# Expert results scattered to token order, shared weights loaded in the norm, and a BF16 inversion

**Profile.** How to read it: one execution, slowest core, us unless ns; L and a number is a source line. 1 busy time by engine, 2 the same in 40 slices (tenths; PEclk the granted TensorE clock), 3 DMA queues, 4 the chain that set the end, 5 groups by cost and what they waited for, 6 DMA issues and landing times. The chain is left out here.

```text
span 2035.0 us, 43168 instructions
## 1 busy us (share of the span) xinstructions
PE 1624.1 (80%) x15006; PEld 1326.3 (65%) x15006; DVE 1294.4 (64%) x3086; ACT 1019.9 (50%) x2524; POOL 910.8 (45%) x788
## 2 busy tenths in 40 slices
PE   1899998359966997038999999999999546999940
PEld 1777776347756997026777777777777436999940
DVE  3577777646672885556565666556665464888865
ACT  1677775232212654035666566666566223777720
POOL 1555552110002553536445655455653104777743
PEclk9899999579986999559999999999999856999975
DMA  2100000120004674310000000000000014666722
GB/s 65 33 26 19 26 26 3 32 77 1 0 0 134 194 215 120 93 66 16 9 9 9 9 9 16 9 9 9 9 9 2 1 32 169 213 224 231 228 59 69
DMA packets 72556, 126.23 MB, mean 62 GB/s; under 512 B 16894, under 2 KB 52458, under 8 KB 67242
## 3 DMA queue, kind: packets, MB, share of 16 engines
q1 hardware_dynamic: 54890, 63.07, 10.3%
q0 software_dynamic: 17472, 60.60, 9.7%
HBM read 108.95 MB, written 14.64 MB: 61 GB/s over the span
## 5 line engine op out<-in xcount | busy, mean ns | idle before, releaser
L1146 DVE CUSTOM_DVE_ANT_0 L_xattn_wq<-attn_psS,attn_off 100x361 f32<-100x361 f32 x256 | 135.3, 529 | 223.0 <-PE attn_psS L1005 222.9
L1093 ACT ACTIVATE L_xattn_wo<-L_xattn_wq,attn_least 100x361 f32<-100x361 f32 x256 | 153.0, 598 | 135.2 <-DVE attn_least L1146 134.6
L1272 POOL TENSOR_TENSOR attn_rms<-attn_rms,minus_half 128x16 f32<-128x16 f32 (+1 forms) x64 | 186.6, 2916 | 5.3
L1941 DVE TENSOR_TENSOR experts_hid_low<-experts_whole,experts_hid_high 128x256 fp32r<-128x256 f32 (+1 forms) x224 | 162.2, 724 | 31.5 <-ACT experts_hid_high L1885 28.5
L679 ACT ACTIVATE attn_probs<-attn_masked,attn_least 100x361 f32<-100x361 f32 x256 | 151.5, 594 | 22.3 <-DVE attn_least L726 14.4
L732 DVE COPY attn_probsT<-attn_psT 128x300 f32<-128x300 f32 x224 | 96.1, 464 | 54.4 <-PE attn_psT L590 54.4
L726 DVE CUSTOM_DVE_ANT_0 attn_masked<-attn_psS,attn_off 100x361 f32<-100x361 f32 x256 | 120.9, 524 | 11.4 <-PE attn_psS L580 11.4
L1011 PEld LDWEIGHTS attn_psT<-identity,L_xattn_wo 100*128 100x128 f32 (+1 forms) x768 | 80.8, 151 | 68.8 <-issue 65.7
L1152 DVE COPY attn_probsT<-attn_psT 128x300 f32<-128x300 f32 x256 | 119.1, 465 | 1.3 <-PE attn_psT L1011 1.2
L1751 POOL DMA_INDIRECT experts_xs<-rows_dram,tokens x72 | 82.3, 1143 | 78.9 <-issue 48.7
L1131 DVE TENSOR_REDUCE attn_sums<-L_xattn_wq 128x8 f32<-128x512 f32 (+2 forms) x128 | 85.0, 673 | 51.0 <-ACT L_xattn_wq L1067 51.0
(11 more groups left out here) (359 smaller groups left out, 5570.8 us busy)
## 6 DMA issues: line engine op xcount, KB each, us to landing
experts_ew_raw<-in_L_ffn_ew_dram SPq DMA_DIRECT2D x48, 512.0 KB, 7.4
attn_ctx_raw<-in_ctx_dram SPq DMA_DIRECT2D x32, 361.0 KB, 3.1
results_dram<-experts_ys SPq DMA_DIRECT2D x20, 256.0 KB
results_dram<-experts_ys SPq DMA_DIRECT2D x16, 250.0 KB
rows_dram<-x_normed SPq DMA_DIRECT2D x2, 1600.0 KB
shared_w<-in_L_ffn_sw_dram SPq DMA_DIRECT2D x6, 512.0 KB, 6.4
x_tokens<-in_x_dram SPq DMA_DIRECT2D x1, 1600.0 KB
out_dram<-x_tokens SPq DMA_DIRECT2D x4, 400.0 KB
```

Source lines behind the costliest of these rows:

```text
L1093: nc.scalar.activation(probs[:, i % 4, :], masked[:, i % 2, :], ACT.Exp, bias=least[:, h:h + 1], scale=-1.0, accum_out=total[:, h:h + 1]). ...
L1146: nc.vector.tensor_tensor_reduce(masked[:, i % 2, :], psS[i % 2][0:S, 0:KEYS], off[:, b % 2, :], 1.0, 3e38, ALU.add, ALU.min, least[:, h:h ...
L1272: pool.tensor_tensor(rms[0:rows, t, :], rms[0:rows, t, :], core.half[0:rows, 0:HEADS], ALU.pow).then_inc(rms_ready, 1)
L1941: v.tensor_tensor(hid[n % 2][1][:, f, :], whole[:, m % 4, :], hid[n % 2][0][:, f, :].bitcast(F32), ALU.subtract).then_inc(split, 1)
```

**Timings so far.**

| what | value |
|---|---|
| median of 3 runs | 2042.22 us (2040.14 to 2042.31) |
| the profiled execution, its own time | 2036.8 us |
| its span | 2035.0 us |
| TensorE busy | 1624.1 us (80%) |
| VectorE busy | 1294.4 us (64%) |
| ScalarE busy | 1019.9 us (50%) |
| GpSimd busy | 910.8 us (45%) |
| GpSimd busy from 1640 to 1960 us (layer 1 routing and experts) | 187.20 of 320 us |
| TensorE busy in the two combinations, 803 to 859 and 1960 to 2035 us | 0 us |

**Computes.**

```python
# layer 0 feed-forward
_, topi = jax.lax.top_k(scores, 2)
def per_expert(gid, w1, w3, w2):
    ...
    vals, idx = jax.lax.top_k(wm, capacity)
    xs = flat[idx]
    y = _swiglu(xs, w1, w3, w2) * jnp.where(valid, vals, 0.0)[:, None]
    return (idx, y)
out = jnp.zeros_like(flat).at[idxs.reshape(-1)].add(ys.reshape(-1, Dx))
out = out + shared.mean(0)
# layer 1 feed-forward
for e in range(8):
    cw = jnp.sum(jnp.where(topk_idx == e, topk_w, 0.0), axis=-1)
    y = jax.nn.gelu(flat @ w1[e].T + b1[e], approximate=False) @ w2[e].T + b2[e]
    out = out + y * cw[:, None]
return _layernorm(out.reshape(b, s, h) + hidden_states, ln_w, ln_b)
```

**Modification.** Four things change. The inversion yields, beside the token of a slot, the destination of its result (token plus 1,600 for the second choice; a spare row for an empty slot), in BF16 one-hots with tile and row as two columns. The experts phase scatters results to that destination by indirect transfers on GpSimd, each waiting for the one before; the combination reads plainly through the sync queue. The layer 0 result buffer is cleared during the first norm. The shared weights load during the norm instead of behind the ranking's exchange through DRAM, which moves into the shared phase, whose loops are unrolled.

```diff
+    def clear_results(self, sync):
+        sync.dma_start(self.result0[0:2 * N].rearrange("(r p) d -> p r d", p=P), spread(self.zeros[:], 2 * N // P)).then_inc(self.cleared, 16)
 # inversion
-                v.tensor_tensor(hot_lo[:], spread(lo_row[:, 0:LO], 2 * B), bcast(lo, LO), ALU.is_equal).then_inc(hot_ready, 1)
+                    v.tensor_tensor(hot_lo[:, half, :], spread(lo_row[:, 0:LO], B), bcast(lo[:, half], LO), ALU.is_equal).then_inc(lo_ready, 1)
...
-                step.then(v.tensor_copy(tokens[0:LO, 0:HI], psI[0:LO, 0:HI]))
+                step.then(v.tensor_copy(tile, psI[0:LO, 0:HI]))
+                step.then(v.scalar_tensor_tensor(row, tile, float(S), psI[0:LO, HI:2 * HI], ALU.mult, ALU.add))
...
+                step.then(v.scalar_tensor_tensor(dests[0:LO, 0:HI], row, -float(S), empty, ALU.add, ALU.add))
...
-                    last = nc.tensor.matmul(psI[0:LO, 0:HI], hot_lo[:, j, :], hot_hi[:, j, :], start=j == 0, stop=j == 2 * B - 1)
+                    pe.wait_ge(lo_ready, j // B + 1)
+                    last = nc.tensor.matmul(psI[0:LO, 0:2 * HI], hot_lo[:, j, :], hot_ts[:, j].rearrange("p a h -> p (a h)"),
+                                            start=j == 0, stop=j == 2 * B - 1)
 # experts
-                    sync.dma_start(result[n * SL:(n + 1) * SL, :].rearrange("(h p) d -> p h d", p=HALF), ys[n % 2][:]).then_inc(y_out[n % 2], 16)
+                def store(n, h):
+                    pool.wait_ge(y_taken, n + 1)
+                    if 2 * n + h > 0:
+                        pool.wait_ge(y_out, 16 * (2 * n + h))
+                    pool.indirect_dma_start(result, bass.IndirectOffsetOnAxis(ap=dests[0:HALF, 2 * n + h:2 * n + h + 1], axis=0),
+                                            ys[n % 2][:, h, :], None).then_inc(y_out, 16)
...
+                    if n > 2:
+                        store(n - 3, 1)
...
+                    if n > 1:
+                        store(n - 2, 0)
+                for n in range(NX - 3, NX):
+                    for h in range(1 if n == NX - 3 else 0, 2):
+                        store(n, h)
 # combination
-                for t in range(B):
-                    for k in range(2):
-                        pool.indirect_dma_start(ys[:, k, t, :], None, result,
-                                                bass.IndirectOffsetOnAxis(ap=slots[:, k, t:t + 1], axis=0)).then_inc(fetched[t // GROUP], 16)
...
+                for g in range(B // GROUP):
+                    pair = slice(g * GROUP, (g + 1) * GROUP)
+                    for k in range(2):
+                        sync.dma_start(ys[:, k, pair, :], rows[:, k, pair, :]).then_inc(fetched[g], 16)
                 if layer == 1:
                     sync.dma_start(ln_w[:], ins["L1_ffn_ln_w"].partition_broadcast(S)).then_inc(loaded, 16)
                     sync.dma_start(ln_b[:], ins["L1_ffn_ln_b"].partition_broadcast(S)).then_inc(loaded, 16)
 # order of the phases
-                        norm_phase(core, "norm_f0", (ins["L0_ffn_gate_w"], None, logits0))
-                        route_phase(core, 0, logits0[:], weights, slots, place, ranking=ranking, following=given)
+                        norm_phase(core, "norm_f0", (ins["L0_ffn_gate_w"], None, logits0), given)
+                        route_phase(core, 0, logits0[:], weights, slots, place, ranking=ranking)
```

More of the change, by code:

```diff
@@ L191, in __init__, with store, load @@
         self.counts = sb("counts", [S, 2, 2, B])
-        self.trash, self.r1, self.r2 = sb("trash", [P, 1]), sb("r1", [S, B]), sb("r2", [S, B])
-        self.temps = sb("temps", [S, 5, B])
+        self.r = sb("r", [S, 2, B])
+        self.temps = sb("temps", [S, 4, 2, B])
+        self.turned = sb("turned", [P, 5, 2, S], BF16)
+        self.bounced, self.back = (core.nc.alloc_semaphore(f"ranking_{n}") for n in ("bounced", "back"))
+    def store(self, sync):
+        for q in range(5):
+            sync.dma_start(self.core.bounce[q].rearrange("h p m -> p h m"), self.turned[:, q]).then_inc(self.bounced, 16)
+    def load(self, sync):
+        sync.wait_ge(self.bounced, 16 * 5)
+        view = self.core.bounce.rearrange("q h (t e) m -> q e (h t) m", e=E0)
+        for part in range(3):
+            rows = slice(part * E0, (part + 1) * E0)
+            sync.dma_start(self.wT[rows].rearrange("e (t m) -> e t m", m=S), view[part]).then_inc(self.back, 16)
+            for k in range(2):
+                sync.dma_start(self.hotT[rows, k, :].rearrange("e (t m) -> e t m", m=S), view[3 + k]).then_inc(self.back, 16)
     def use(self, ph, weights):
         self.ps, self.weights = ph.ps("psR", [P, 2, 512]), weights
-        self.selected, self.ranked, self.passed = ph.sem("selected"), ph.sem("ranked"), ph.sem("passed")
+        self.selected, self.ranked, self.passed = ph.plain("selected"), ph.plain("ranked"), ph.plain("passed")
     def which(self, n, u):
@@ L215, in compare @@
         number, tile, k, half = self.which(n, u)
-        dve.wait_ge(self.selected, CREDIT + number + 1)
+        dve.wait_ge(self.selected, number + 1)
         self.nc.vector.scalar_tensor_tensor(
-            self.above[:].rearrange("p (a m) -> p a m", a=2), self.ps[0:S, :, 0:400], self.weights[:, k, bass.ds(tile, 1)],
-            self.before[:, bass.ds(N - tile * S + half * self.HALF, self.HALF)].rearrange("p (a m) -> p a m", a=2),
-            ALU.subtract, ALU.is_gt, accum_out=self.counts[:, half, k, bass.ds(tile, 1)]).then_inc(self.ranked, 1)
@@ L223, in place @@
[L223 to L244, removed]
@@ new lines, in compare, with place @@
+            self.above[:].rearrange("p (a m) -> p a m", a=2), self.ps[0:S, :, 0:400], self.weights[:, k, tile:tile + 1],
+            self.before[:, N - tile * S + half * self.HALF:N - tile * S + (half + 1) * self.HALF].rearrange("p (a m) -> p a m", a=2),
+            ALU.subtract, ALU.is_gt, accum_out=self.counts[:, half, k, tile:tile + 1]).then_inc(self.ranked, 1)
+    def place(self, v, step, place):
+        weights, r = self.weights, self.r[:]
+        t1, t2, t3, rank = (self.temps[:, k] for k in range(4))
+        step.then(v.tensor_tensor(rank, self.counts[:, 0], self.counts[:, 1], ALU.add))
+        step.then(v.tensor_scalar(t1, rank, float(HALF0), None, ALU.is_ge))
+        step.then(v.scalar_tensor_tensor(place[:, 0], t1, -float(HALF0), rank, ALU.mult, ALU.add))
+        step.then(v.scalar_tensor_tensor(t2, r, -2.0, t1, ALU.mult, ALU.add))
+        step.then(v.tensor_scalar(t3, rank, float(CAP0), 2.0 * E0, ALU.is_ge, ALU.mult))
+        step.then(v.scalar_tensor_tensor(place[:, 1], t2, 2.0 * E0, t3, ALU.add, ALU.add))
+        step.then(v.tensor_scalar(t1, rank, float(CAP0), None, ALU.is_lt))
+        step.then(v.tensor_tensor(weights[:], weights[:], t1, ALU.mult))
@@ L291, in _, with norm_phase @@
                 act.wait_ge(gates_ready, 1)
-def norm_phase(core, name, router=None, following=None):
+def norm_phase(core, name, router=None, following=None, clearing=False):
     nc = core.nc
@@ L327, in _ @@
                     following.load(sync)
+                if clearing:
+                    core.clear_results(sync)
             @block.vector
@@ L1312, in slot_shape, with route_phase @@
     return (HALF0, 2 * E0) if layer == 0 else (P, NBLK1 * BLK1 // P)
-def route_phase(core, layer, logits, weights, slots, place, blocks=None, ranking=None, following=None):
+def route_phase(core, layer, logits, weights, slots, place, blocks=None, ranking=None):
     nc, ins = core.nc, core.ins
@@ L1331, in route_phase @@
         if layer == 0:
-            trash_i = ph.sb("trash_i", [P, 1], I32)
-            trash, before, wT, hotT, r1, r2 = ranking.trash, ranking.before, ranking.wT, ranking.hotT, ranking.r1[:], ranking.r2[:]
-            turned = ph.sb("turned", [P, 5, 2, S], BF16)
+            before, wT, hotT, r1, r2 = ranking.before, ranking.wT, ranking.hotT, ranking.r[:, 0, :], ranking.r[:, 1, :]
+            turned = ranking.turned
             rest = ph.sb("rest", [P, 2, S])
@@ L1505, in _, with invert_phase @@
                         step.then(v.tensor_copy(blocks[:, 1, :], be[:, 0, :]))
-def invert_phase(core, layer, place, tokens, slots=None, ranking=None):
+def invert_phase(core, layer, place, tokens, dests, ranking=None):
     nc = core.nc
@@ L1516, in invert_phase @@
         lo_i, lo_row = ph.sb("lo_i", [S, P], I32), ph.sb("lo_row", [S, P])
-        id_i, ids = ph.sb("id_i", [S, B], I32), ph.sb("ids", [S, B])
-        hot_lo, hot_hi = ph.sb("hot_lo", [S, 2 * B, LO]), ph.sb("hot_hi", [S, 2 * B, HI])
+        t_i, ts = ph.sb("t_i", [S, 2 * B], I32), ph.sb("ts", [S, 2 * B])
+        s_i, ss, trash = ph.sb("s_i", [P, 1], I32), ph.sb("ss", [P, 1]), ph.sb("trash", [P, 1])
+        hot_lo = ph.sb("hot_lo", [S, 2 * B, LO], BF16)
+        hot_hi, hot_ts = ph.sb("hot_hi", [S, 2 * B, HI]), ph.sb("hot_ts", [S, 2 * B, 2, HI], BF16)
+        found_rows = ph.sb("found_rows", [P, 4, HI])
         psI = ph.ps("psI")
```

(82 more changed lines are left out.)

159 lines of the change are left out of this document (69 added, 90 removed).

**Effect.** New time over old: 1.0207, so slower.

| what | before | after |
|---|---|---|
| median | 2041.57 us (4 runs, 2040.14 to 2042.31) | 2082.74 us (4 runs, 2081.04 to 2088.37) |
| ratio | | 1.0207, 95% interval 1.0186 to 1.0229 |
| span of the profiled execution | 2035.0 us | 2082.4 us |

The change made the kernel 2.1% slower, where 1.5% faster was forecast. The medians lie 41.2 us apart and the two profiled spans 47.4 us, since the profiled execution before (2036.8 us) was faster than its median. The table cuts both spans at the same events: the first transfer or instruction of one phase to that of the next. An experts phase is split again at the start of VectorE's last copy of results: up to it are the "blocks", and from it to the first transfer of the combination is the "tail".

A forecast was written before the change was run, and what follows sets the result against it. Phases end at barriers, so terms add phase by phase, with VectorE pacing layer 0's combination and GpSimd layer 1's experts: -18 -13 -10 -14 +6 +15 +3 = -31, so 2011 us, between 1992 and 2031 us.

The forecast's parts named there:

- Shared weights in the norm: Shared phase: weights loaded in the norm are there at the barrier, ending ScalarE's 21.50 us idle; about 18 us less.
- BF16 inversion of layer 0: Layer 0 inversion: the product's 13.65 us after its last one-hot becomes some 3 us in BF16; 13 us less.
- ranking places and clearing: Working out ranking places and clearing the result buffer: 3 us more.
- Inversion of layer 1: Layer 1 inversion: BF16 product, half under the building of the one-hots; 10 us less.
- Combination of layer 0: Layer 0 combination: plain loads replace 42 us of gathers, VectorE's eight groups set the pace; 22 us less, net 14 with stores.
- Combination of layer 1: Layer 1 combination: VectorE's 2.62 us wait per group goes, late norm weights eat the gain; store tail makes net 6 us more.
- Layer 0 has room: Layer 0 experts: GpSimd has room for the scattered stores; no time was added for its blocks.
- The landing itself: End of layer 0 experts: the last four scattered stores wait for each other, at 2.9 us of landing and more each.
- Experts of layer 1: Layer 1 experts: two stores of 1.3 us exceed GpSimd's 1.43 us idle by some 1.2 us per block; 15 us more.
- The tails: End of each experts phase: ordered stores wait for each other; about 8 us later in layer 0, 6 us in layer 1.
- The way to the other side: Layer 1: GpSimd's stores also wait behind their queue's weight loads, 3 us per block, some 2045 us; slower overall had chance 0.06.

**Why the prediction was wrong.**

The main cause of the slowdown is the scatter of the results on GpSimd. With the scatter undone (results stored in slot order by the sync queue and gathered again in the combinations) and the rest of the change kept the kernel took 2011.52 us, with it 2082.74 us: 71.2 us more. In the traces the two experts phases lost 99 us against the kernel before, and the plain loads of the combinations gave back 25. GpSimd runs in order and already gathers rows and splits down weights for the next blocks, so both the waits of the stores and their own time land in front of the work that TensorE waits for.

The forecast was 31 us less; 41 us more came between the medians and 47 us between the profiled spans, which the points below divide. Point by point:

- Shared weights in the norm, BF16 inversion of layer 0, and ranking places and clearing: 28 us less forecast (18 + 13 - 3), 25.1 us less measured. The wait for the weights fell from 21.50 to 1.67 us, the product from 13.65 to 3.80 us.
- Inversion of layer 1: 10 us less forecast, 7.9 us measured.
- Combination of layer 0: 22 us less forecast, 21.9 us measured. VectorE sets the pace, as was argued.
- Combination of layer 1: the forecast was that the layer norm's weights queue behind the rows and eat the gain. They landed 18.1 us after the phase began instead of 3.9, and 2.8 us were won.
- "Layer 0 has room": **this step failed**, at 39.6 us in the blocks against none. The forecast charged the order of the stores to the end of the phase alone and gave no number for this step. GpSimd did stand idle for 3.88 us per block, more than two stores of 1.3 us take. But a store that must wait for the landing of the one before it holds GpSimd through that landing, in every block. The landings came to 62.6 us of waiting in the phase, 52.1 us of them in the blocks; TensorE waited 31.7 us for the down split behind them, for which it had not waited before, and the block went from 9.63 to 12.3 us. When each store waited only for the store one block earlier, so that two were in flight, 35.5 of the 53.9 us that the phase had lost came back.
- The landing itself was taken from gathers of 100 rows, 2.9 us. A store of 125 rows takes some 4.7 us from issue to issue, of which GpSimd's own part is 1.19 us. When 120 of the 125 rows were written it was 3.45 us, with 1.00 us of GpSimd, and the phase lost 22.2 us instead of 53.9.
- Experts of layer 1: the mechanism was right and **the size was off**, 32.3 us for 15. Room of 1.43 us per block was held against two stores of 1.3 us; they took 1.89 + 1.01 us and two gaps of 0.30 us, 3.5 us, and the period went from 12.3 to 14.3 us or a little more. When two other transfers per block were taken off GpSimd the period was 12.3 us again, with the stores still in order. With two stores in flight it stayed at 14.3 us.
- The tails: 8 and 6 us forecast, 14.2 and 12.8 us measured. The last five or six stores of a phase go one by one, 4.7 us apart in layer 0 and 3.16 us in layer 1, where four stores at 2.9 us and more had been reckoned. In layer 1 3.7 us of the tail are not the stores': the last has landed, and the sync engine waits for TensorE's queue at the barrier (0.2 us before).

The way to the other side that the forecast had named, stores held up behind the weight loads of their queue in layer 1, was not it: of the 34 stores in the blocks of layer 1 only two waited for a landing, and with the weight loads left in place the period came back. That one store of a block takes 1.89 us of GpSimd and the other 1.01 us goes with VectorE's work beside it: the long ones start while VectorE splits weights, and end 0.87 or 0.88 us after that split does. No run took the split away.

The kernel without the scatter ended at 2011.5 us, the very number that was forecast for the whole change. That is chance: in the forecast the combinations paid for most of the scatter (22 of 29 us), and they paid a quarter of it (25 of 99).

Two smaller things. The granted clock of TensorE in the blocks of layer 0 averaged 0.88 against 0.93 before, and 0.92 with two stores in flight, where 1.00 and 0.50 are its levels of 2.4 and 1.2 GHz; the same 1216 matmuls were busy for 162.1, 151.4 and 153.6 us. The kernel whose TensorE waited most between its products had the lowest clock; no run changed one without the other. (The 0.84 of the whole phase also holds the tail, 21.5 us at 0.50 without a product.) And 4.8 us in the first attention, where some matmuls of 128x362 took 0.51 us instead of 0.33, are not the change's: the kernel with the scatter undone, which clears only the spare rows of the result buffer, has them too (313.6 us), and the one with two stores in flight, which clears it, does not (309.0).

**What to carry to other kernels.**

Before work is moved to an engine that runs in order, list what it already does for the next block, and charge it with each wait of the new work, not only with its busy time; room in its idle time is no room for a wait. When transfers must be ordered, the price of one is issue plus landing, measured on transfers of the same row count, and the last ones of a phase are paid in full. When transfers move out of a phase and their work lands on an engine of another phase, what that engine has left there decides: here two combinations gave 25 us and the experts phases took 99 us.

**What the runs showed of the hardware.**

- The time of an ordered scattered store of 1 KB rows does not go by its bytes: from issue to issue 125 rows took 4.5 to 4.8 us, 120 rows 3.45 us, and 128 rows (layer 1) 3.16 us. GpSimd's own share was 1.19, 1.00 and 0.97 us. The Trainium skill, page "DMA: Bandwidth & Descriptors", section "Why a DMA increments its semaphore by 16 and not by 1", says that a transfer is spread over the largest number of engines up to 16 that divides its outer dimensions; by that rule 125 rows go over 5, 120 over 15 and 128 over 16. The traces agree: the records of a store's packets show most often 5, 15 and 16 packets under way at once, and 1.6 to 1.9, 0.73 and 0.52 us from the first packet to the end of the last. They don't name the engines.
- The time that an indirect transfer takes of GpSimd goes with what VectorE does beside it. Of the 32 scattered stores of layer 1 between 1749 and 1973 us, 15 started while VectorE split weights (1.22 us each); they took 1.07 to 1.89 us, and all 15 ended 0.86 to 0.88 us after the end of that split, whenever they had started. The other 17 took 1.00 to 1.15 us, and two that stood right behind a bias load took 1.00 us, so the transfer ahead is not what makes a store long. That GpSimd is held up by VectorE's split fits every one of them; no run took the split away.
- In the inversion of layer 0 VectorE's one-hots took 5.23 us in BF16, in two halves, where one FP32 operation of the same size had taken 4.33 us. The first half, which ran while GpSimd multiplied another one-hot for 3.87 us, took some 3.0 us, and the second, after that work had ended, 2.23 us. That GpSimd's work beside it is the reason fits these times and was not isolated.
